# Maxima subtracted by TensorE, product centred in place by VectorE, whole weight loads, shorter routing

**Trace summary.** One profiled execution on the slowest core, in us unless ns is written; L12 is line 12 of the kernel. 1 busy time (PEld: TensorE's weight loads), 2 busy tenths in 40 slices (PEclk: granted clock), 3 DMA queues, 4 the chain that ended last, 5 costly groups with the idle time before them and its releaser, 6 DMA issues.

```text
span 176.1 us, 3042 instructions; the slowest of 8 cores (172.8 to 176.2 us)
## 1 busy us (share of the span) xinstructions
PE 154.0 (87%) x998; PEld 124.7 (71%) x998; DVE 106.8 (61%) x259; ACT 105.1 (60%) x202; POOL 104.0 (59%) x108
## 2 busy tenths in 40 slices
PE   6888698888897996979997989999999996999960
PEld 5677597677685875558874858888888785778740
DVE  3046488989799999976596541831103251646772
ACT  1796999999999997856437145406137056051311
POOL 7896388901109999287986606853904971849010
PEclk9999999999999999999999999999999999999997
DMA  4889300095002297508420392342064054000002
GB/s 110 201 290 268 138 4 2 6 287 191 0 4 71 77 241 193 204 13 247 127 103 0 142 363 99 124 148 81 4 176 181 7 185 167 4 0 0 0 28 91
DMA packets 7086, 20.14 MB, mean 114 GB/s; under 512 B 792, under 2 KB 1816, under 8 KB 7072
## 3 DMA queue, kind: packets, MB, share of 16 engines
q1 hardware_dynamic: 7072, 19.96, 36.5%
HBM read 19.44 MB, written 0.52 MB: 113 GB/s over the span
## 4 chain that ended last, share of the span: by engine, by line
PE 45%; ACT 21%; DVE 11%; DMA 9%; issue 7%; POOL 4%; SPq 1%; POOLq 0%; ACTq 0%; DVEq 0%
PE bank L881 17%; PE bank L1012 15%; DMA weights_raw<-w 9%; ACT probs L527 7%; PE bank L323 5%; ACT weights_hi_lo L452 5%; PE bank L867 5%; POOL weights_hi_lo L415 3%; ACT probs_hi L535 2%; DVE probs_lo L691 2%; ACT qT L518 2%; DVE powers L782 1%; PE bank L940 1%; PE bank L943 1%; PE bank L974 1%
## 5 line engine op out<-in xcount | busy, mean ns | idle before, releaser
L415 POOL TENSOR_TENSOR weights_hi_lo<-weights_raw,weights_hi_lo 128x512 fp32r<-128x512 f32 x69 | 87.2, 1287 | 48.0 <-ACT weights_hi_lo L452 47.8
L881 PE MATMUL bank<-weights_hi_lo,xT_hi_lo 128*128 128x512 f32 x192 | 51.3, 402 | 2.8 <-issue 2.1
L452 ACT ACTIVATE weights_hi_lo<-weights_raw 128x1024 fp32r<-128x1024 f32 (+1 forms) x38 | 37.2, 988 | 15.0 <-DMA weights_raw<-w 8.5
L881 PEld LDWEIGHTS bank<-weights_hi_lo,xT_hi_lo 128*128 128x128 f32 x192 | 34.2, 188 | 10.8 <-issue 3.1
L1012 PE MATMUL bank<-weights_hi_lo,hT_hi_lo 128*128 128x512 f32 (+1 forms) x138 | 36.9, 402 | 0.2 <-ACT hT_hi_lo L550 0.2
L1012 PEld LDWEIGHTS bank<-weights_hi_lo,hT_hi_lo 128*128 128x128 f32 (+1 forms) x138 | 24.7, 188 | 6.1 <-ACT hT_hi_lo L550 0.6
L867 PE MATMUL bank<-weights_hi_lo,xT_hi_lo 128*128 128x256 f32 x168 | 26.0, 287 | 1.0 <-ACT xT_hi_lo L474 0.7
L867 PEld LDWEIGHTS bank<-weights_hi_lo,xT_hi_lo 128*128 128x128 f32 x168 | 23.1, 188 | 2.7 <-ACT xT_hi_lo L474 0.9
L527 ACT ACTIVATE probs<-bank,minus_max 128x128 f32<-128x128 f32 (+1 forms) x64 | 23.3, 468 | 0.0
L559 ACT ACTIVATE hT_hi_lo<-bank 128x512 fp32r<-128x512 f32 (+2 forms) x12 | 6.5, 544 | 23.6 <-PE bank L323 18.5
L686 DVE TENSOR_REDUCE minus_max<-bank 128x2 f32<-128x512 f32 (+1 forms) x24 | 16.3, 684 | 1.4 <-PE bank L943 1.4
(11 more groups left out here) (114 smaller groups left out, 197.5 us busy)
## 6 DMA issues: line engine op xcount, KB each, us to landing
weights_raw<-w SPq DMA_DIRECT2D x31, 512.0 KB, 4.9
weights_raw<-w SPq DMA_DIRECT2D x7, 256.0 KB, 6.4
x<-x SPq DMA_DIRECT2D x2, 256.0 KB, 4.6
late_rows<-rows SPq DMA_DIRECT2D x1, 512.0 KB, 8.8
out<-x_normed SPq DMA_DIRECT2D x4, 128.0 KB, 1.8
constants_f<-cf SPq DMA_DIRECT2D x1, 84.0 KB, 2.3
identity_raw<-ident SPq DMA_DIRECT2D x1, 64.0 KB, 4.8
mask_raw<-mask SPq DMA_DIRECT2D x1, 64.0 KB, 6.8
```

What stands on the lines that cost most here:

```text
L415: pool.tensor_tensor(lo, full, hi, ALU.subtract).then_inc(w_lo["pool"], 1)
L452: act.activation(hi, full, ACT.Copy).then_inc(w_hi["act"], 1)
L881: ins = pe.matmul(bank, xT[t][:, a, k * P:(k + 1) * P], weight(name, k, b), start=s == 0 and k == 0 and b == 0, stop=final and s == 3 and ...
```

**Old kernel.**

| What | Value |
|---|---|
| median of 3 runs | 178.81 us |
| the profiled execution's own time | 178.75 us |
| its span on the slowest core (5) | 176.2 us |
| spans of the eight cores | 172.8 to 176.2 us |
| TensorE matmul busy in the span | 154.0 us, 87% |
| VectorE, ScalarE, GpSimd busy | 106.8, 105.1, 104.0 us |
| split of a 512-wide activation on VectorE (L774) | 684 ns |
| copy of qT, 512 wide, from PSUM on ScalarE (L518) | 598 ns |
| centring of x on ScalarE (L470), 6 times | 743 ns each |
| cast of the two expert numbers (L752), 2 times | 1210 ns each |

**Task.**

```python
x = x + _layernorm(_L0_attn_ref(_layernorm(x), ...))   # 32 heads of 16, 8 KV heads, causal, rope, softmax, dense
x = x + _layernorm(_L0_ffn_ref(_layernorm(x), ...))    # base + top-2 of 28 experts of rank 8
x = x + _layernorm(_L1_attn_ref(_layernorm(x), ...))   # powers 1..6 of a distance, and a gated FFN of 1248
x = x + _layernorm(_L1_ffn_ref(_layernorm(x), ...))    # silu(x w1 + b1) * (x w2 + b2), then w3, b3

def _layernorm(x, axis=-1, eps=1e-05):
    m = jnp.mean(x, axis=axis, keepdims=True)
    v = jnp.var(x, axis=axis, keepdims=True)
    return (x - m) / jnp.sqrt(v + eps)
...
scores = jnp.einsum('bqhd,bkhd->bhqk', q, k) * SM_SCALE
scores = jnp.where(mask[None, None], scores, jnp.finfo(scores.dtype).min)
probs = jax.nn.softmax(scores, axis=-1)
...
logits = xf @ gate_W.T
top_vals, top_idx = jax.lax.top_k(logits, TOP_K)
top_probs = jax.nn.softmax(top_vals / TEMP, axis=-1)
gate_full = jnp.zeros((N, N_EXPERTS)).at[jnp.arange(N)[:, None], top_idx].add(top_probs)
h = jnp.einsum('nd,erd->ner', xf, lora_A) * (gate_full * SCALING)[:, :, None]
```

**Patch.** The scores' sign is now positive. In tile 0, VectorE writes the negated maxima of the four segments, TensorE adds them to the scores in PSUM (the identity times the maxima, broadcast over 512 columns), and ScalarE takes one exponential over 512 columns instead of four over 128. Tile 1 still uses the bias of the exponential. The product in PSUM is centred in place by VectorE right after its statistics, and one VectorE step scales it and adds it to x, in place of scaled sum, shift and a ScalarE pass; in the last layer ScalarE adds the input's mean to x beforehand. The first three weights are loaded whole instead of in halves, the identity comes with the constants, and queries are computed before keys and values. Routing keeps the index in PSUM and folds one comparison into a later step. The order of steps on every engine is new.

```diff
-x.0 cf.0 brow.0 w.0.1 id.0 w.0.2 w.1.1 x.1 w.1.2 w.2.1 mask.0 w.2.2 w.4.0 w.3.0 w.5.0 w.6.0 ...
+x.0 x.1 cf.0 brow.0 w.1.0 w.0.0 w.2.0 mask.0 w.3.0 w.5.0 w.4.0 w.6.0 ...
...
 def exps(u):
     t, _, _, nj = unit(u)
+    if u >= PF:
+        act.wait_ge(probt_done, u - PF + 1)
+    if t == 0:
+        act.wait_ge(shift_done, u + 1)
+        act.activation(pf[:, u % PF, :], Sb[u % 2][:, :], ACT.Exp).then_inc(exp_done, 1)
+        return
     n = H // (2 * nj)
     act.wait_ge(max_done, u + 1)
-    if u >= PF:
-        act.wait_ge(probt_done, u - PF + 1)
     for j in range(2 * nj):
         ins = act.activation(pf[...], Sb[...], ACT.Exp,
-                             scale=-1.0, bias=nb[:, u % 4, j:j + 1])
+                             bias=nb[:, u % 4, j:j + 1].bitcast(F32))
...
+def shift_by_max(u):
+    _, _, _, nj = unit(u)
+    pe.wait_ge(max_done, u + 1)
+    pe.matmul(Sb[u % 2][:, :].rearrange("p (j k) -> p j k", j=2 * nj), mi[:, 0, :],
+              nb[:, u % 4, 0:2 * nj].unsqueeze(2).broadcast_to([P, 2 * nj, H // (2 * nj)]), start=False,
+              stop=True, skip_group_check=True).then_inc(shift_done, 1)
...
 # bstat, after the variance
-    if n == 3:
-        ch.link(dve.tensor_scalar(mvb[t][:, 3:4], mvb[t][:, 0:1], -1.0, None, ALU.mult))
+    dve.tensor_scalar(Ob[t][:, :], Ob[t][:, :], mvb[t][:, 0:1], None, ALU.subtract).then_inc(oc_done[t], 1)
 def back(t, n):
+    dve.wait_ge(oc_done[t], n + 1)
     dve.wait_ge(brstd_done[t], n + 1)
     if n == 3:
-        dve.tensor_scalar(shift[t][:, :], mvb[t][:, 3:4], rsb[t][:, :], m0[t][:, 0:1], ALU.mult, ALU.add)
-    else:
-        dve.tensor_scalar(shift[t][:, :], mvb[t][:, 0:1], rsb[t][:, :], -1.0, ALU.mult, ALU.mult)
+        dve.wait_ge(mean_in[t], 1)
+        for h in range(2):
+            c = slice(256 * h, 256 * h + 256)
+            dve.scalar_tensor_tensor(out=xn[t][:, c], in0=Ob[t][:, c], scalar=rsb[t][:, :],
+                                     in1=xn[t][:, c], op0=ALU.mult, op1=ALU.add).then_inc(x_ready[t][h], 1)
+        return
     dve.wait_ge(xc_ready[t], n + 1)
-    for c in ((slice(0, 256), slice(256, H)) if n == 3 else (slice(0, H),)):
-        dve.scalar_tensor_tensor(out=xn[t][:, c], ..., in1=X[t][:, c], ...).then_inc(xs_ready[t], 1)
+    if n:
+        dve.wait_ge(fvar_done[t], n + 1)
+    dve.scalar_tensor_tensor(out=X[t][:, :], in0=Ob[t][:, :], scalar=rsb[t][:, :], in1=X[t][:, :],
+                             op0=ALU.mult, op1=ALU.add).then_inc(xc_ready[t], 1)
...
 # ScalarE: the passes after the scaled sum go, one over x before the last layer's end comes
-    act.activation(X[t][:, :], xn[t][:, :], ACT.Identity, bias=shift[t][:, :]).then_inc(xc_ready[t], 1)
-    act.activation(xn[t][:, c], xn[t][:, c], ACT.Identity, bias=shift[t][:, :]).then_inc(x_ready[t][h], 1)
+    act.wait_ge(xc_ready[t], 4)
+    act.activation(xn[t][:, :], X[t][:, :], ACT.Identity, bias=m0[t][:, 0:1]).then_inc(mean_in[t], 1)
...
 def route(t, n):
+    index, second = Tb[t][:, 3 * P:3 * P + 8].bitcast(U32), Tb[t][:, 3 * P + 32:3 * P + 32 + NE]
-        ch.link(dve.max_index(i8[t][:, :], m8[t][:, :], lg))
-        ch.link(dve.tensor_copy(sm[:, 6:8], i8[t][:, 0:2]))
-        dve.tensor_scalar(gate[t][:, 0, :], iota, sm[:, 6:7], None, ALU.is_equal)
-        dve.tensor_scalar(spare, iota, sm[:, 7:8], None, ALU.is_equal)
+        ch.link(dve.max_index(index, m8[t][:, :], lg))
+        ch.link(dve.tensor_copy(sm[:, 6:8], index[:, 0:2]))
         return
     dve.wait_ge(exp_ready[t], 1)
+    dve.tensor_scalar(second, iota, sm[:, 7:8], sm[:, 1:2], ALU.is_equal, ALU.mult)
     ch.link(dve.tensor_scalar(sm[:, 2:3], sm[:, 1:2], 1.0, 0.5, ALU.add, ALU.mult))
-    dve.reciprocal(sm[:, 4:5], sm[:, 2:3])
-    ch.link(dve.scalar_tensor_tensor(out=gate[t][:, 1, :], in0=spare, scalar=sm[:, 1:2],
-                                     in1=gate[t][:, 0, :], op0=ALU.mult, op1=ALU.add))
+    ch.link(dve.scalar_tensor_tensor(out=gate[t][:, :], in0=iota, scalar=sm[:, 6:7], in1=second,
+                                     op0=ALU.is_equal, op1=ALU.add))
+    ch.link(dve.reciprocal(sm[:, 4:5], sm[:, 2:3]))
...
-    nc = bacc.Bacc("TRN2", ..., dynamic_dma_scratch_size=256)
+    nc = bacc.Bacc("TRN2", ..., dynamic_dma_scratch_size=64)
```

More of the change, by code:

```diff
@@ L51 @@
 NB = 4
-C_KT, C_QT, C_IOTA, C_DISC, C_SIGN, C_ROWS = 0, 64, 128, 156, 163, 164
-NCF = 168
+C_ID, C_KT, C_QT, C_IOTA, C_DISC, C_SIGN, C_ROWS = 0, 128, 192, 256, 284, 291, 292
+NCF = 296
 UNITS = NKV + 2 * NKV
@@ L70 @@
 SP_ORDER = """
-x.0 cf.0 brow.0 w.0.1 id.0 w.0.2 w.1.1 x.1 w.1.2 w.2.1 mask.0 w.2.2 w.4.0 w.3.0 w.5.0 w.6.0 w.8.0 w.10.0 w.7.0 w.9.0
-w.11.0 w.12.0 w.14.0 w.13.0 w.15.0 lp.0 w.16.0 w.18.0 w.17.0 w.20.0 w.19.0 w.21.0 w.22.0 w.24.0 w.23.0 w.25.0 late.0
-w.26.0 w.27.0 w.28.0 w.31.0 w.30.0 w.29.0 w.32.0 w.33.0 w.34.0 out.0.0 out.0.1 out.1.0 out.1.1
+x.0 x.1 cf.0 brow.0 w.1.0 w.0.0 w.2.0 mask.0 w.3.0 w.5.0 w.4.0 w.6.0 w.8.0 w.9.0 w.10.0 w.7.0 w.12.0 w.13.0 w.11.0
+w.16.0 w.14.0 lp.0 w.17.0 w.20.0 w.15.0 w.18.0 w.19.0 w.21.0 w.24.0 w.22.0 w.25.0 w.23.0 late.0 w.27.0 w.26.0 w.28.0
@@ L74 @@
+w.29.0 w.31.0 w.30.0 w.32.0 w.34.0 w.33.0 out.0.0 out.0.1 out.1.0 out.1.1
 """
 ACT_ORDER = """
[L77 to L85, removed]
@@ L86 @@
-hhi.1.3 silu.0.2 whi.28.0 whi.30.0 whi.29.0 hhi.0.5 hhi.1.4 whi.31.0 silu.1.2 centre.0.3 whi.33.0 whi.32.0 xhi.0.3
-hhi.1.5 centre.1.3 xhi.1.3 whi.34.0 silu.0.3 hhi.0.6 silu.1.3 hhi.1.6 fin.0.1 fin.1.1
+centre.0.0 norm.0 const.1 const.0 bias.0 xhi.0.0 whi.1.1 centre.1.0 whi.1.2 norm.1 whi.0.1 whi.0.2 xhi.1.0 whi.2.1
+whi.2.2 qhi.0.0 evac.0 whi.3.0 qkeep.0.0 khi.0 whi.5.0 const.2 kkeep.0 whi.4.0 qhi.0.1 evac.1 qkeep.0.1 qhi.1.0 exp.0
+whi.6.0 khi.1 phi.0 exp.1 qkeep.0.2 qkeep.0.3 qhi.1.1 exp.2 phi.1 exp.3 whi.8.0 phi.2 exp.4 kkeep.1 exp.5 phi.3 phi.4
@@ new lines @@
+qkeep.1.0 exp.6 whi.9.0 exp.7 phi.5 exp.8 phi.6 exp.9 qkeep.1.1 phi.7 exp.10 exp.11 phi.8 phi.9 qkeep.1.2 qkeep.1.3
+exp.12 phi.10 phi.11 exp.13 chi.0 whi.7.0 phi.12 exp.14 phi.13 exp.15 whi.12.0 phi.14 exp.16 whi.10.0 exp.17 phi.15
+phi.16 exp.18 phi.17 phi.18 exp.19 xhi.0.1 exp.20 orders.0 whi.13.0 phi.19 exp.21 phi.20 whi.16.0 whi.11.0 exp.22
+phi.21 rexp.0 exp.23 phi.22 phi.23 whi.14.0 hhi.0.0 whi.17.0 chi.1 whi.15.0 xhi.0.2 whi.18.0 whi.20.0 xhi.1.1 whi.19.0
+hhi.0.1 whi.21.0 rexp.1 silu.0.0 hhi.1.0 hhi.0.2 whi.22.0 xhi.1.2 whi.23.0 silu.1.0 silu.0.1 hhi.1.1 whi.24.0 hhi.0.3
@@ L88 @@
+whi.25.0 whi.26.0 hhi.1.2 whi.27.0 hhi.1.3 hhi.0.4 whi.28.0 whi.29.0 whi.31.0 silu.0.2 silu.1.1 hhi.0.5 whi.30.0
+whi.32.0 hhi.1.4 silu.1.2 hhi.1.5 xhi.0.3 xhi.1.3 whi.33.0 silu.0.3 whi.34.0 silu.1.3 hhi.0.6 mean.0 hhi.1.6 mean.1
 """
 DVE_ORDER = """
-fill.8 stats.0 xlo.0.0 stats.1 ropek.0 klo.0 rope.0.0 xlo.1.0 qlo.0.0 rope.0.1 max.0 qlo.0.1 max.1 ropek.1 max.2
-rope.1.0 klo.1 plo.0 max.3 plo.1 max.4 rope.1.1 qlo.1.0 max.5 plo.2 max.6 plo.3 qlo.1.1 plo.4 max.7 ctx.0.0 ctx.0.1
-max.8 plo.5 max.9 plo.6 ctx.0.2 plo.7 max.10 ctx.0.3 max.11 plo.8 max.12 max.13 clo.0 plo.9 plo.10 max.14 max.15
@@ L99 @@
-hmul.1.2 xlo.0.3 hlo.1.5 fstat.0.3 bstat.1.2 back.1.2 xlo.1.3 gbias.0 ubias.0 fstat.1.3 hmul.0.3 gbias.1 ubias.1
-hmul.1.3 hlo.0.6 hlo.1.6 bstat.0.3 back.0.3 fin.0.0 bstat.1.3 back.1.3 fin.1.0
+fill.8 stats.0 stats.1 xlo.0.0 rope.0.0 xlo.1.0 qlo.0.0 ropek.0 klo.0 rope.0.1 rope.1.0 max.0 ropek.1 max.1 qlo.0.1
+rope.1.1 max.2 klo.1 max.3 plo.0 qlo.1.0 qlo.1.1 max.4 plo.1 max.5 plo.2 ctx.0.0 max.6 plo.3 max.7 plo.4 max.8 ctx.0.1
+max.9 plo.5 plo.6 max.10 max.11 plo.7 ctx.0.2 max.12 plo.8 plo.9 max.13 ctx.0.3 plo.10 plo.11 max.14 clo.0 max.15
@@ new lines @@
+plo.12 ctx.1.0 plo.13 max.16 max.17 plo.14 bstat.0.0 max.18 plo.15 plo.16 max.19 back.0.0 plo.17 max.20 plo.18 xlo.0.1
+max.21 fstat.0.1 ctx.1.1 plo.19 max.22 plo.20 max.23 route.0.0 plo.21 route.0.1 plo.22 plo.23 ctx.1.2 hlo.0.0 ctx.1.3
+bstat.0.1 clo.1 back.0.1 fstat.0.2 xlo.0.2 bstat.1.0 back.1.0 fstat.1.1 xlo.1.1 powers.0.0 powers.0.1 hlo.0.1
+route.1.0 route.1.1 hmul.0.0 hlo.1.0 bstat.1.1 back.1.1 xlo.1.2 fstat.1.2 hlo.0.2 powers.1.0 powers.1.1 hlo.1.1
+hmul.1.0 hlo.0.3 hlo.1.2 hmul.0.1 hlo.0.4 hmul.0.2 hlo.1.3 hlo.0.5 hmul.1.1 bstat.0.2 hlo.1.4 back.0.2 hmul.1.2
@@ L107 @@
[L107 to L110, removed]
+fill.2 fill.3 fill.4 fill.6 fill.0 fill.7 fill.5 rsf.0.0 rsf.1.0 bias.0 wlo.1.1 wlo.1.2 wlo.0.1 wlo.0.2 wlo.2.1
@@ new lines @@
+wlo.2.2 fill.1 wlo.5.1 wlo.4.1 wlo.4.2 vparts.0 vparts.1 wlo.5.2 wlo.3.1 wlo.8.1 wlo.6.1 wlo.6.2 orders.0 wlo.3.2
+wlo.8.2 wlo.9.2 wlo.7.1 wlo.7.2 wlo.12.1 wlo.9.1 wlo.10.2 rsb.0.0 wlo.10.1 wlo.12.2 wlo.13.1 rsf.0.1 wlo.16.2 wlo.11.2
+wlo.16.1 wlo.11.1 wlo.14.2 wlo.14.1 wlo.17.1 rsb.0.1 wlo.15.2 rsf.0.2 wlo.17.2 rsb.1.0 wlo.15.1 wlo.20.1 wlo.20.2
+rsf.1.1 wlo.18.1 wlo.21.2 wlo.19.2 wlo.18.2 wlo.21.1 wlo.19.1 rsb.1.1 wlo.22.2 wlo.22.1 wlo.23.2 rsf.1.2 wlo.23.1
+wlo.24.2 wlo.25.2 wlo.24.1 wlo.27.2 wlo.26.2 wlo.25.1 wlo.26.1 wlo.27.1 wlo.28.1 wlo.28.2 wlo.31.2 wlo.29.1 wlo.29.2
@@ L111 @@
```

(74 more changed lines are left out.)

68 lines of the change are left out of this document (18 added, 50 removed).

**Estimate beforehand.** Up to about 78 us the vector and scalar engines set the pace, with TensorE behind. Savings of 0.5 (exponentials), 1.5 and 1.0 (routing, tiles 1 and 0) and 0.5 (end) sum to 3.5 us: 175.3 us, range 172.3 to 178.6.

**After the run.** Run time went down by 5.1%.

| | before | after |
|---|---|---|
| median | 178.77 us (178.4 to 179.2, 4 runs) | 169.74 us (169.45 to 169.87, 4 runs) |
| ratio | | 0.949, 95% interval 0.947 to 0.952 |
| spans of the eight cores | 172.8 to 176.2 us | 164.3 to 166.6 us |

The change makes the kernel 9.0 us faster (178.77 - 169.74), against 3.5 us forecast. In some of the executions behind this document one die ran at a lower granted clock and took longer; the ratios, and the figures on how far the cores of a run lie apart, leave these out, the medians in microseconds do not.

The account below looks back on a forecast made before the run.

Parts of the forecast that it names:

- The exponentials, credited 0.5 us: Tile 0's attention: one wide exponential per unit frees 3.6 us of ScalarE, added matmuls cost TensorE 3.2 us; 0.5 us gained.
- Routing, credited 2.5 us for both tiles: Routing's two 1.2 us VectorE steps shrink, about 2 us saved a tile; credited 1.5 us for tile 1, 1.0 for tile 0.
- Centring, credited 0.5 us at the end: Centring in PSUM: nothing credited between layers; at the kernel's end a shift and last pass go, 0.5 us net.
- The start: Kernel start: whole weights come later, but the queries' split no longer waits behind a late weight; 0 us net.
- The strongest way to the other side: Attention: extra matmuls and subtractions lengthen it by 3.2 us and cost a later clock drop, about 180 us; slower 0.10.

**Why the prediction was wrong.**

The main cause of the measured 9.0 us: three reworked computations and orders of steps that were made for them, together. The computations take 7.1 us of work off ScalarE (105.1 to 98.0 us busy) and the long steps out of VectorE's routing; the orders let TensorE use the time, which idles 13 us instead of 22. With all three old computations and the new orders the kernel is no faster than before (ratio 1.003, 0.999 to 1.007). With all three new ones in the old orders it gains 1.8 us (0.990, 0.981 to 0.999). Both together give 0.949.

Put back one at a time in the kernel after, the old computations cost 4.4 us (four exponentials with a bias instead of a wide one with the maxima subtracted by TensorE; ratio 0.974 against 0.949), 3.9 us (routing with long steps; 0.971) and 2.1 us (centring by ScalarE; 0.961), 10.4 us in sum; by the intervals each of these is good to 1 to 2 us.

The forecast was 175.3 us with a range from 172.3 us; measured were 169.74. Every computation was priced by the waits and idle times of the kernel before, so in its orders, and the new orders were not priced. In those orders the three computations brought less than the forecast (1.8 us against 3.5), in the new ones each brought more than its credit. Point by point:

- **The exponentials, credited 0.5 us, brought 4.4 us in the new orders. This is the step that failed most.** It said that 3.6 us off ScalarE would be paid back with 3.2 us of matmuls on a TensorE that had only 0.54 us free in 6. The 3.6 us were about right: with four exponentials ScalarE is busy 101.9 us, with the wide one 98.0, 3.9 less. Both halves of the price were wrong. A 512-column matmul lasts 396 ns, but matmuls overlap: in the chain of waits of the kernel after six of the seven shifts in it take 0.22 to 0.24 us, the seventh, right behind its maximum, 0.48, and eight ordinary matmuls in a row take 1.87 us, 0.23 each. Eight shifts are 1.8 us (8 x 0.22), not 3.2. The Trainium skill, in "TensorE: Matmul & The Clock Gate", section "Back-to-back issue gap", gives N/2.4 + 2.5 ns as the gap of a single warm matmul, 216 ns for 512 columns; the trace agrees. For a sustained stream the same section gives about 131 ns at 512 columns; the eight in a row stand 0.23 us apart here, and the measurement decides. And TensorE's free time was counted, not its reason. With four exponentials put back in the kernel after, the first matmul of the next scores waits 4.7 us in 30 for them, with the wide one 0.4 us, and TensorE's busy time in these 30 us goes from 23.25 to 28.48. The kernel before showed this wait too, 1.5 us in the same 30 us and 3.1 over the span on the same core, the largest of all on TensorE. That it grows to 4.7 us in the new orders also says that a part of the 4.4 us is the bad fit of these orders with four exponentials.
- **Routing, credited 2.5 us for both tiles, brought 3.9 us in the new orders and about 2.3 us alone in the kernel before** (177.23 against 179.53 us, a loose figure). That the long steps carry to the end was right, the size about right for the old orders and low for the new. With the old routing in the new orders, TensorE waits 3.1 us for VectorE's splits of probabilities, which stand behind the routing steps, against 0.4 us; between 66 and 78 us TensorE is busy 9.46 of 12 us and the mean granted clock is 0.86, between its levels of 2.4 and 1.2 GHz, where the kernel after has 11.11 us and 1.00. A third step was long there, a subtraction of two 128x1 columns (1.13 us on core 4, where the kernel after has 0.21), which the forecast did not count. What makes these steps long, a wait for GpSimd, stands in the last section; the forecast gave no reason.
- **Centring, credited 0.5 us at the end and nothing in between, brought 2.1 us.** The end gave 0.9 us: from the last aggregate to the end of the span 4.2 us against 5.1. The nothing in between fits the kernel before, where TensorE waits for ScalarE's centring pass on no core. It was wrong for the new orders: with the old centring in them TensorE's transposes wait for the pass three times between 48 and 104 us on core 4, 1.8 us in all.
- **The new orders were not priced at all.** Alone they bring nothing (1.003). But in the old orders the wide exponential leaves ScalarE idle for 6.2 of 30 us while TensorE gets no busier (26.74 without it, 26.08 with it), and costs the fastest core 2.8 us; in the new ones it gives 4.4 us. The place of the shift matmuls in the old orders was mine, and another may cost less, so this shows what an unfitting order costs, not what the best fit would give.
- **The start was priced at 0 us, and it is nearly so**: on one core the first maximum of the scores comes at 20.2 us before and 20.5 after, the median of the eight cores goes from 21.5 to 20.9. The whole loads were not run by themselves.
- The strongest way to the other side, an attention stage longer by the 3.2 us of added matmuls, did not come true in the kernel after; in the old orders such a lengthening is there. From the first to the last maximum a core takes 48.8 to 48.9 us with the wide exponential in the old orders, 45.7 to 46.6 without it there, 47.5 to 48.4 in the kernel before, and 41.7 to 41.8 in the kernel after.

A part of the worth of the new orders and loads is the slowest core, which sets the time. The cores of a run end 2.3 to 2.5 us apart in the kernel after, 1.5 to 3.7 with the new orders and the old computations, and in the kernel before 3.4 in its profiled run and 3.8 to 7.4 beside the experiments. Orders and loads were not separated in this. One source was found: in the old orders a late load held two weight splits on ScalarE for 1.91 us, the activation split behind them came late, and TensorE idled 1.69 us. With only these two splits moved behind it, TensorE went on there although the load was late by 1.06 us; 0.5 to 0.9 us of such waits were left on four cores. The kernel after has two of the last weight splits behind both activation splits of the last layer, and none of these waits. In the ratio (0.974 with the move, 0.985 without) the intervals overlap, so its size stays open.

**What to carry to other kernels.**

Price a matmul by how far back-to-back ones stand apart in the chain (0.23 us here), not by its mean duration (0.40 us), and ask of an engine's idle time what ended it: idle time that waits for the engine you relieve is room for the work you add. Make the orders of in-order engines anew after each such exchange, and judge both together: here the orders alone were worth 0%, the computations alone 1%, and both 5%. A wait that the old order does not show (the centring pass, 0 us) can be one that the new order would have. Look at the spread of the cores as well as at the slowest. In an in-order queue, put the steps that wait for a load behind those that other engines wait for.
